# Cross-attention and a mixture of experts on one core: score products one place sooner, the fourth transposed scores ahead of the second burst

### What is the reference?

```python
# x, ctx_2048: 64 sequences of 64 channels x 256 positions
def _L0_xattn_ref(x, c, ...):                      # 8 heads of 8 channels, queries from x, keys and values from c
    q = _apply_rotary(q_emb, split_heads(_proj(x, Wq, bq)))
    k = _apply_rotary(k_emb, split_heads(_proj(c, Wk, bk)))
    v = split_heads(_proj(c, Wv, bv))
    scores = jnp.einsum('bhtc,bhsc->bhts', q, k) / math.sqrt(K_CH)
    p_attn = jax.nn.softmax(scores, axis=-1)
    out = jnp.einsum('bhts,bhsc->bhtc', p_attn, v)
    ...
    return _proj(out, Wo, bo)
x = x + _L0_xattn_ref(_layernorm(x), ctx_2048, ...)
x = x + _L0_ffn_ref(_layernorm(x), ...)            # 16 experts, the best 2 of each token, and one shared expert
```

### What does the change do?

The score product of each head moves one place sooner on TensorE: the first head of batch r + 3 is formed at place 6 of step r, where before it stood at place 0 of step r + 1, and the second to the fourth move up likewise. The fifth head's product (k = 4) and the fourth head's transposed scores now stand ahead of the second burst at place 2, and the sixth head's product just behind it. The three score banks are used in plain rotation. ScalarE copies the values to `O` behind the fourth exponential; before, it did so ahead of it. VectorE's order stays as it was.

```diff
-        taken = [((n - 11) % 16 % 3, 1)[(n - 11) % 16 == 15] for n in range(2 * H)]
-        S_BANK = (taken[:H], taken[H:])
-        S_BACK = [[next(d for d in range(1, 9) if taken[H * m + k - d] == taken[H * m + k]) for k in range(H)]
-                  for m in range(2)]
+        def scores_bank(r, k):
+            return bank_s[(H * (r + 2) + k) % 3]
...
-                    if k == 2 and at.has(-1):
+                    if k == 3 and at.has(-1):
                         wait(act, s_PV, at.value(2, 0))
                         wait(act, s_T1, at.value(1, -1))
                         nc.scalar.activation(O[:], bank_o[:, 0:T], ACT.Copy).then_inc(s_Oe, 1)
...
+            def scores(r, k):
+                c = (r + 2) % 4
+                if k == 0:
+                    pe.wait_ge(s_stk[c], 32 * ((r + 2) // 4 + 1))
+                wait(pe, s_red, H * (r + 2) + k + 1 - 3)
                 for t in range(2):
+                    last = nc.tensor.matmul(scores_bank(r, k)[:, T * t:T * t + T],
                                             Q[c][0:KR, ORDER[k], P * t:P * t + P], K[c][0:KR, ORDER[k], :],
                                             start=True, stop=True)
                 last.then_inc(s_S, 1)
+            def turned_scores(at, k):
+                c = at.mod(4)
+                if k == 0:
+                    pe.wait_ge(s_mr[at.mod(2)], 16 * (at.r // 2 + 1))
+                wait(pe, s_exp, at.value(8, k - 4 if (at.r, k) >= (WIDE, 5) else k - 1 if (at.r, k) < (WIDE, 2) else 0))
...
                 for k in range(H):
-                    if at.has(2):
-                        for head in {3: (), 6: (6, 7), 7: ()}.get(k, (k,)):
-                            scores(at, head)
+                    if at.r == -2 and k == 0:
+                        scores(at.r, 0)
+                    if at.has(2) and k in (0, 1, 5):
+                        scores(at.r, (1, 2, None, None, None, 6)[k])
+                    if k == 6:
+                        if at.has(2):
+                            scores(at.r, 7)
+                        if at.has(3) and at.r > -3:
+                            scores(at.r + 1, 0)
...
+                    if at.has(0) and k != 3:
+                        turned_scores(at, k)
                     if k == 2 and at.has(2):
-                        scores(at, 3)
+                        scores(at.r, 3)
...
                         nc.tensor.transpose(bank_a[:].bitcast(BF16)[0:4 * H, 0:P], ...).then_inc(s_TM, 1)
+                    if k == 2 and at.has(2):
+                        scores(at.r, 4)
+                    if k == 2 and at.has(0):
+                        turned_scores(at, 3)
                     if k == 2 and at.has(-1):
                         values(at, 1)
+                    if k == 2 and at.has(2):
+                        scores(at.r, 5)
```

More of the change, by code:

```diff
@@ L1167, in step @@
                         nc.vector.tensor_reduce(M[:, c, 2 * ORDER[k]:2 * ORDER[k] + 2],
-                                                bank_s[S_BANK[c][k]][:].rearrange("p (a s) -> p a s", a=2),
+                                                scores_bank(at.r, k)[:].rearrange("p (a s) -> p a s", a=2),
                                                 AX.X, ALU.max).then_inc(s_red, 1)
@@ L1390, in values @@
                 last.then_inc(s_PV, 1)
-            def scores(at, k):
-                c = at.mod(4, 2)
+            def scores(r, k):
+                c = (r + 2) % 4
                 if k == 0:
-                    v = 32 * ((at.r + 2) // 4 + 1)
-                    wait(pe, s_stk[c], v if at.i is None else 32 * at.i + v)
-                wait(pe, s_red, at.value(8, 16 + k + 1 - S_BACK[at.mod(2)][k]))
+                    pe.wait_ge(s_stk[c], 32 * ((r + 2) // 4 + 1))
+                wait(pe, s_red, H * (r + 2) + k + 1 - 3)
                 for t in range(2):
-                    last = nc.tensor.matmul(bank_s[S_BANK[at.mod(2)][k]][:, T * t:T * t + T],
+                    last = nc.tensor.matmul(scores_bank(r, k)[:, T * t:T * t + T],
                                             Q[c][0:KR, ORDER[k], P * t:P * t + P], K[c][0:KR, ORDER[k], :],
@@ L1404, in scores @@
                 last.then_inc(s_S, 1)
+            def turned_scores(at, k):
[3 more added lines that the diff above has]
+                wait(pe, s_exp, at.value(8, k - 4 if (at.r, k) >= (WIDE, 5) else k - 1 if (at.r, k) < (WIDE, 2) else 0))
+                if (at.r, k) == (WIDE, 2):
+                    pe.wait_ge(s_red, H * NB)
+                for s in range(2):
+                    last = nc.tensor.matmul(bank_of_scores(at.r, k)[:, T * s:T * s + T],
+                                            K[c][0:MROW + 2, ORDER[k], P * s:P * s + P],
+                                            Q[c][0:MROW + 2, ORDER[k], :], start=True, stop=True)
+                last.then_inc(s_ST, 1)
             def step(at):
```

### What does the profiler show before the change?

How to read it: one execution, slowest core, us unless ns; L and a number is a source line. 1 busy time by engine, 2 the same in 40 slices (tenths; PEclk the granted TensorE clock), 3 DMA queues, 4 the chain that set the end, 5 groups by cost and what they waited for, 6 DMA issues and landing times.

```text
span 735.8 us, 19409 instructions
## 1 busy us (share of the span) xinstructions
PE 686.5 (93%) x5941; PEld 481.4 (65%) x5941; DVE 583.0 (79%) x1535; ACT 522.1 (71%) x1211; POOL 470.0 (64%) x817
## 2 busy tenths in 40 slices
PE   2699999999999999999999999999888999999994
PEld 1355666666666666666666666665476888888783
DVE  6779999999899989989989999998447534466666
ACT  3268898988888888888888888887631355455451
POOL 3666777665877877777878777772453035665553
PEclk9999999999999999999999999999899999999998
DMA  5557635445555564445554445443183445788775
GB/s 158 176 163 204 180 110 141 136 130 166 146 164 176 153 192 132 147 148 140 158 151 135 152 142 161 146 125 111 45 279 103 124 117 164 222 249 289 227 230 169
DMA packets 97147, 118.81 MB, mean 161 GB/s; under 512 B 12821, under 2 KB 81304, under 8 KB 97049
## 3 DMA queue, kind: packets, MB, share of 16 engines
q1 hardware_dynamic: 89684, 100.16, 45.8%
q0 software_dynamic: 6864, 16.93, 6.5%
q10 hardware_dynamic: 500, 0.49, 0.3%
HBM read 76.87 MB, written 42.11 MB: 162 GB/s over the span
## 4 chain that ended last, share of the span: by engine, by line
PE 61%; issue 11%; DVE 9%; DMA 7%; ACT 7%; POOL 1%; SPq 1%; another core or an unknown queue 0%; ACTq 0%; DVEq 0%; POOLq 0%
PE bank_st L1454 10%; PE bank_o L1386 10%; PE bank_s L1401 9%; PE bank_st L1576 9%; DVE M L1167 5%; PE bank_s L1594 4%; ACT Pr L835 3%; PE bank_st L1364 3%; DMA QK<-Mt 3%; PE bank_b L1435 2%; DMA QK<-parts 2%; PE bank_b L1470 2%; PE bank_s L1371 1%; PE bank_b L1463 1%; PE bank_b L1564 1%
## 5 line engine op out<-in xcount | busy, mean ns | idle before, releaser
L1167 DVE TENSOR_REDUCE M<-bank_s 128x2 f32<-128x512 f32 x512 | 340.6, 681 | 40.6 <-PE bank_s L1401 35.8
L835 ACT ACTIVATE Pr<-bank_st 128x512 f32<-128x512 f32 x503 | 291.8, 595 | 31.9 <-PE bank_st L1454 27.5
L1401 PE MATMUL bank_s<-QK 72*128 72x256 bf16 x1024 | 192.1, 279 | 9.3 <-DMA QK<-parts 6.0
L1454 PE MATMUL bank_st<-QK 98*128 98x256 bf16 x1006 | 196.3, 277 | 3.9 <-DMA QK<-Mt 3.0
L1386 PE MATMUL bank_o<-Pr,wide 128*32 128x256 f32 x2048 | 139.8, 389 | 0.5 <-ACT Pr L835 0.5
L1454 PEld LDWEIGHTS bank_st<-QK 98*128 98x128 bf16 x1006 | 82.9, 98 | 77.1 <-ACT Pr L835 29.0
L771 POOL DMA_INDIRECT results<-Pr,ids_out x79 | 78.5, 994 | 80.1 <-issue 45.4
L1401 PEld LDWEIGHTS bank_s<-QK 72*128 72x128 bf16 x1024 | 96.8, 99 | 38.7 <-DVE M L1167 13.8
L739 POOL TENSOR_TENSOR work<-turned,tab 128x256 f32<-128x256 f32 x62 | 45.6, 736 | 86.9 <-ACT turned L801 84.2
L1576 PE MATMUL bank_st<-QK,xn 128*128 x316 | 82.2, 383 | 1.0 <-issue 1.0
L694 POOL DMA_INDIRECT slots<-ring,slot x64 | 64.2, 1004 | 26.7 <-issue 13.0
(11 more groups left out here) (176 smaller groups left out, 1063.7 us busy)
## 6 DMA issues: line engine op xcount, KB each, us to landing
QK<-parts SPq DMA_DIRECT2D x127, 288.0 KB
parts<-parts_sb SPq DMA_DIRECT2D x64, 192.0 KB, 2.4
wide<-slots SPq DMA_DIRECT2D x79, 130.0 KB
ctx_kv<-ctx_dram SPq DMA_DIRECT2D x64, 128.0 KB, 2.7
xT_all<-results SPq DMA_DIRECT2D x14, 512.0 KB
QK<-w_gu SPq DMA_DIRECT2D x8, 512.0 KB
parts<-parts_sb SPq DMA_DIRECT2D x31, 128.0 KB, 2.9
X<-x_dram SPq DMA_DIRECT2D x7, 512.0 KB, 5.6
```

The source lines that it names most:

```text
L835: nc.scalar.activation(Pr[k][:], bank_of_scores(at.r, k)[:], ACT.Exp, scale=SCALE).then_inc(s_exp, 1)
L1167: nc.vector.tensor_reduce(M[:, c, 2 * ORDER[k]:2 * ORDER[k] + 2], bank_s[S_BANK[c][k]][:].rearrange("p (a s) -> p a s", a=2), AX.X, ALU.ma ...
L1401: last = nc.tensor.matmul(bank_s[S_BANK[at.mod(2)][k]][:, T * t:T * t + T], Q[c][0:KR, ORDER[k], P * t:P * t + P], K[c][0:KR, ORDER[k], :] ...
L1454: last = nc.tensor.matmul(bank_of_scores(at.r, k)[:, T * s:T * s + T], K[c][0:MROW + 2, ORDER[k], P * s:P * s + P], Q[c][0:MROW + 2, ORDER ...
```

### What were the times without the change?

| | |
|---|---|
| median of 3 runs | 736.51 us (733.92 to 736.51) |
| the profiled execution: its time, its span | 737.84 us, 735.8 us |
| busy in the span: PE, DVE, ACT, POOL | 686.5, 583.0, 522.1, 470.0 us |
| busy in 300 to 400 us (loop of steps): PE, DVE, ACT, POOL | 98.46, 90.13, 87.52, 77.10 us |
| the chain that ended last | PE 61%, issue 11%, DVE 9%, DMA 7%, ACT 7% |
| VectorE's maxima (L1167) | 512 times, mean 681 ns |
| ScalarE's exponentials (L835) | 503 times, mean 595 ns |

### Faster or slower?

New time over old: 1.0552, so slower.

The changed kernel takes 778.09 us (median; 772.69 to 782.23) where the kernel before takes 736.93 us: ratio 1.0552, interval 1.0521 to 1.0583. It is slower by 41 us, nearly all of it in the loop of steps: from the first to the last start of a transposed score product on its two own banks the traces have 495.5 us before and 533.5 us now. All times are of executions in the faster of two states; a single one, of 797.28 us in the experiment with the operand reads issued first, fell in the slower state and is left out.

The account below looks back on a forecast made before the run. The prediction took TensorE, busy almost throughout, as the path, with idle time mostly from order; 0.15 us a step less waiting for exponentials, about 10 us over 64 steps, gave 726.5 us, between 714 and 739.

Parts of the forecast that it names:

- VectorE and ScalarE would have work during the burst: Second burst: a maximum for VectorE and an exponential (0.59 us) for ScalarE fill their waits, 0.51 and 0.38 us a step.
- a third of 0.46 us a step: TensorE's wait for exponentials in the loop: a third comes off, 0.15 us a step, about 10 us over 64 steps.
- TensorE's own work stays: TensorE in the loop: no instruction is removed, so only its wait for exponentials, 0.46 us a step, can come off.
- its rival: Next batch's first product waits for sixth maximum and operand read: 0.2 us a step, about 749 us; slower had chance 0.15.
- VectorE's gain: VectorE's wait for score products in the loop, 20.0 us in 300 us: 0.51 us a step, 33 us over 64 steps.

### Why was the prediction wrong?

The prediction was 726.5 us, and the kernel took 778.09, because two reorderings each hold up the seventh transposed scores: one makes the fifth exponential, for whose end they wait, come later, the other puts a product ahead of them that waits itself. TensorE, which issues in order and was close to full, can't take other work in the meantime.

**The first cause is the order around the second burst: with this part of the change alone the kernel took 769.84 us, 3.9% above the kernel before.** The prediction said that VectorE and ScalarE would have work during the burst and that TensorE would then wait less for exponentials, a third of 0.46 us a step. The first half of that is right: the fourth exponential ran during the burst. The step from there to TensorE's time is what failed: its wait for exponentials was 18.0 us in 300 us of the loop before, 23.8 us with this part alone and 18.2 us in the changed kernel. Two things were left out.

Two products ahead of the burst, taken to cost nothing as TensorE's own work stays, make it start 0.69 and 0.73 us later in even and odd steps, not the 0.44 that they take, because they stand between the transpose of the maxima and the burst, which both load weights of 32 columns; a stop of 0.21 us before bursts came 72 times in 36 steps, before 38 times in 39.

And the exponential done during the burst doesn't shorten what follows the burst. The fifth exponential writes a buffer that the second burst reads, so in either order it waits for the burst's end, and a later burst moves it. It also stood behind the projection, a product for a later batch, and ScalarE's copy of it (the turned copy), both still behind the burst, so ScalarE stood idle twice there (0.29 and 0.35 us in one even step of the changed kernel); its wait for the projection went from 0.2 us in 300 us to 12.8 with this part alone. The fifth exponential ended 0.46 and 0.95 us later than before, and the seventh transposed scores start when it ends. Moving the fifth transposed scores and its exponential directly behind the burst brought this part from 769.84 to 754.30 us, putting the transpose back beside the burst brought it to 763.41, and both together to 747.68.

The Trainium skill, page "TensorEngine Tiling (Array Packing)", section Key Properties, says that changing the tiling mode drains TensorE. The trace agrees: from the 32-column transpose to the 32-column burst lay 0.01 us, and with products of 128-column weights between them the burst had 0.21 us of idle before it. The page gives no duration.

**The second cause is the next batch's first product, which the change put ahead of the seventh transposed scores: with the products moved sooner and the burst left as before the kernel took 767.37 us, and with this one product moved back 748.19.** The prediction named this mechanism as its rival: the product would wait for the sixth maximum and for an operand read, with a stall of 0.2 us a step and 749 us. The mechanism was right, its size was not. The operand read takes 5.5 to 7.3 us from issue to where the waiting product starts, and the product stands about 6 us after the issue. In the changed kernel it waited for the read in 16 of 35 steps for up to 2.5 us, 13.9 us in 300 us, or 0.39 us a step. The sixth maximum held it in odd steps, 13 of the 44 looked at, for 5.5 us in all; moving the product back takes away both waits, so the 19 us stand for both.

The read also stands in a loop: the read of the next slot isn't issued until the eighth transposed scores are formed, and those now stand behind the product that waits for the read before it. From issue to the waiting product are 5.5 us at the least, from there to the eighth transposed scores 1.8 us and from those to the next issue 0.5 us, together 7.8 us or more where the whole step before took 7.73; this is an estimate from the records, and no run tried the loop by itself. In the kernel before the product had the whole step, and waited for the read once, for 0.2 us.

The Trainium skill, page "DMA: Bandwidth & Descriptors", section Rules for kernel authors, advises to issue a DMA early and to wait on its semaphore late. This case agrees: where the product stood about 7.5 us after the read's issue (the products sooner, the first one moved back), no wait for the read was left, and where it stood about 6 us after it, the wait came 19 times, 14.5 us in 300 us.

**The two losses don't add.** Alone they are 3.9% and 3.5%, together 5.5%. Both hold up the same instruction: when the first product alone was moved back in the changed kernel, the time fell only from 778.09 to 774.02 us, and the seventh transposed scores then waited for the fifth exponential, which ended 0.06 us before they started.

**VectorE's gain was real but worth nothing.** Its wait for products fell from 20.0 to 13.7 us in 300 us, and it got a new one of 18.8 us for the turned copy, which stands in ScalarE's chain behind the burst (16.5 us with the burst part alone, 16.3 us with the products sooner alone). Being ahead in its list only moved its idle time to the next instruction that depends on that chain.

What stays open: with both orders around the burst mended, 0.7% of that part's loss is left, and with the first product moved back 0.9% of the other part's, of which the trace shows only that the even steps are longer. The plain rotation of the three banks is in all these runs and wasn't tried alone. Whether the two mended orders would speed the kernel before as well wasn't tried either.

### What carries over to other kernels?

Filling an engine's idle time during a long block is worth something only if the work behind the block gets shorter too: follow the chain from the block's end to the next thing that waits, and move what that chain needs first. Work put ahead of a full engine's block delays everything behind the block by its own length and by what the changes of weight shape cost. And before an instruction is moved ahead of the last user of a buffer, look whether the wait that it brings along (here a read that can't start until a buffer is free) closes a loop through that very user.

### What was not expected of the hardware?

- Where weights of 128 and of 32 columns alternate, TensorE shows 0.21 us of idle before the 32-column burst. With the 32-column transpose directly ahead of the burst, the burst behind it has none, but then the transpose has the stop: one stop for the group instead of one for each. With the transpose put there the kernel got 6 us faster (769.84 to 763.41 us); the stops fell by half a stop a step, because the transpose had been without a stop in about every second step.
- With the context loads (2 of 128 KB) issued directly behind the operand reads (2 of 288 KB), the product that waited for the reads started 6.1 to 6.7 us after their issue in even steps, where it had been 5.5 to 6.3 (once 7.0), though the reads were issued sooner in the mean.
